# A gated cross-attention block: last output projection by halves, two transpositions and half a difference moved, a gate and a query copy later

## The diff under test

- The projection of the last tile (t = 3, in all steps but the last) is made in two halves of 256 output columns, the first into `s_bank[0]`, the second into `g_bank[1]`. Residual sum and statistics follow by halves, and epsilon is added on DVE in place of POOL.
- `x2_transposed(1)` moves from behind that projection into its second half, `x2_transposed(2)` one chunk ahead within query 3.
- The second half of the last tile's difference moves from DVE to POOL.
- `xk_low(1)` comes ahead of `gated(3)` on DVE; on ACT the copy of query 3 comes behind `xk_high(0)` and `xk_high(1)`.

```diff
@@ pool: norm
-                pool.wait_ge(mean_ready[which], 2 * n)
-                nc.gpsimd.tensor_tensor(ve[:, which, t:t + 1], mv[:, which, t, 1:2], eps[:, :], ALU.add).then_inc(var_eps_ready[which], 1)
-                pool.wait_ge(var_eps_ready[which], n)
+                summed = n if which == 0 else i * (TT - 1) + t + 1
+                if last:
+                    pool.wait_ge(var_last, i + 1)
+                else:
+                    pool.wait_ge(mean_ready[which], 2 * summed)
...
@@ pool: new, called behind difference(i, 2)
+            def difference_last(i):
+                pool.wait_ge(x2_ready, (i + 1) * TT)
+                pool.wait_ge(xk_mixed, i * C + 2)
+                nc.gpsimd.tensor_tensor(diff[:, 2:4, N - P:N], x2[:, 2:4, N - P + 1:N + 1], x2[:, 2:4, N - P:N],
+                                        ALU.subtract).then_inc(diff_last[1], 1)
@@ scalar: end of step
-                if pre:
-                    q_split(i + 1, 3, True, ffn)
-                for c in range(C):
-                    xk_high(i, c)
+                q_high(i + 1, 3, True)
+                xk_high(i, 0)
+                xk_high(i, 1)
+                q_copy(i + 1, 3, ffn)
+                xk_high(i, 2)
+                xk_high(i, 3)
@@ vector: new
+            def aggregate_last(i, values, first, second):
+                nc.vector.tensor_scalar(nm[:, 1, TT - 1:TT], first, second, -0.5, ALU.add, ALU.mult).then_inc(mean_last, 1)
+                nc.vector.bn_aggr(mv[:, 1, TT - 1, :], values).then_inc(aggregated, 1)
+                dve.wait_ge(aggregated, i + 1)
+                nc.vector.tensor_scalar(ve[:, 1, TT - 1:TT], mv[:, 1, TT - 1, 1:2], EPS, None, ALU.add).then_inc(var_last, 1)
+            def residual_last(i):
+                t = TT - 1
+                dve.wait_ge(x1_loaded[t], 16 * (i + 1))
+                for h in range(2):
+                    if h == 0:
+                        dve.wait_ge(wo_half, i + 1)
+                    else:
+                        dve.wait_ge(wo_done, i * TT + t + 1)
+                    nc.vector.tensor_tensor(x1[:, t, half(h)], WO_LAST[h][:, half(h)], x1[:, t, half(h)],
+                                            ALU.add).then_inc((x1_half, x1_ready)[h], 1)
...
+                    nc.vector.bn_stats(stats_last[:, h, :], x1[:, t, half(h)]).then_inc((bn_half, bn_ready[1])[h], 1)
...
@@ vector: end of step
-                residual(i, 3)
+                residual_last(i)
                 norm2_last(i)
-                difference_last(i, 0)
+                difference_last(i)
                 mix_k(i, 0)
-                difference_last(i, 1)
                 mix_k(i, 1)
                 xk_low(i, 0)
+                xk_low(i, 1)
                 if ffn:
                     gated(i - 1, TT - 1, V_BANK[TT - 1])
-                xk_low(i, 1)
                 mix_k(i, 2)
@@ tensor: maxima
+                if not first and r == 4:
+                    pe.wait_ge(x1_half, i)
@@ tensor: project
-                product(WO_BANK[t][:, :], lambda s, c: buf3[:, s, c, cols(t)], lambda m, c: WoT[:, m, c, :], C, whole).then_inc(wo_done, 1)
+                if t < TT - 1 or not pre:
+                    product(WO_BANK[t][:, :], lambda s, c: buf3[:, s, c, cols(t)], lambda m, c: WoT[:, m, c, :], C, whole).then_inc(wo_done, 1)
+                else:
+                    pe.wait_ge(reduced, (i + 1) * MAX_UNITS + 13)
+                    for h in range(2):
+                        product(WO_LAST[h][:, half(h)], lambda s, c: buf3[:, s, c, cols(t)], lambda m, c: WoT[:, m, c, half(h)],
+                                C, before if h else None).then_inc((wo_half, wo_done)[h], 1)
@@ tensor: end of step
-                    project(i, 3, pre)
-                    x2_transposed(i, 1)
+                    project(i, 3, pre, at(2, lambda: x2_transposed(i, 1)))
                     pe.wait_ge(x1_ready, i * TT + 3)
-                    query(i + 1, 3, True, at(3, lambda: x2_transposed(i, 2)))
-
+                    query(i + 1, 3, True, at(2, lambda: x2_transposed(i, 2)))
                     x2_transposed(i, 3)
```

More of the change, by code:

```diff
@@ L106, in flamingo_block @@
         stats = sb("stats", [P, 2, TT, 6], F32)
+        stats_last = sb("stats_last", [P, 2, 6], F32)
         mv = sb("mv", [P, 2, TT, 2], F32)
@@ L186, in flamingo_block @@
         xn2_last, x2_half = sem("xn2_last"), sem("x2_half")
+        wo_half, x1_half, bn_half, mean_last, aggregated, var_last = (
+            sem(n) for n in ("wo_half", "x1_half", "bn_half", "mean_last", "aggregated", "var_last"))
         diff_last = [sem("diff_last01"), sem("diff_last23")]
@@ L220, in flamingo_block @@
         X2_END = [o_bank, d_bank, d_bank, d_bank]
+        WO_LAST = [s_bank[0], g_bank[1]]
         Q_BANK = [g_bank[n] for n in (1, 0, 1, 0)]
@@ L507, in norm @@
                 last = which == 1 and t == TT - 1
-                pool.wait_ge(mean_ready[which], 2 * n)
-                nc.gpsimd.tensor_tensor(ve[:, which, t:t + 1], mv[:, which, t, 1:2], eps[:, :], ALU.add).then_inc(var_eps_ready[which], 1)
-                pool.wait_ge(var_eps_ready[which], n)
+                summed = n if which == 0 else i * (TT - 1) + t + 1
[3 more added lines that the diff above has]
+                    pool.wait_ge(mean_ready[which], 2 * summed)
+                    nc.gpsimd.tensor_tensor(ve[:, which, t:t + 1], mv[:, which, t, 1:2], eps[:, :], ALU.add).then_inc(var_eps_ready[which], 1)
+                    pool.wait_ge(var_eps_ready[which], summed)
                 nc.gpsimd.tensor_tensor(rstd[:, which, t:t + 1], ve[:, which, t:t + 1], minus_half[:, :], ALU.pow).then_inc(rstd_ready[which], 1)
@@ L1118, in moments2 @@
                 moments(1, i, t, x1[:, t, :])
+            def aggregate_last(i, values, first, second):
[13 more added lines that the diff above has]
+                                            ALU.add).then_inc((x1_half, x1_ready)[h], 1)
+                    if h == 0:
+                        dve.wait_ge(x1_half, i + 1)
+                    else:
+                        dve.wait_ge(x1_ready, i * TT + t + 1)
+                    nc.vector.bn_stats(stats_last[:, h, :], x1[:, t, half(h)]).then_inc((bn_half, bn_ready[1])[h], 1)
+                dve.wait_ge(bn_half, i + 1)
+                dve.wait_ge(bn_ready[1], i * TT + t + 1)
+                aggregate_last(i, stats_last[:, :, :], stats_last[:, 0, 1:2], stats_last[:, 1, 1:2])
             def norm2_last(i):
@@ L1125, in norm2_last, with difference_last @@
                                         ALU.subtract, ALU.mult).then_inc(xn2_last, 1)
[L1127 to L1135, removed]
+            def difference_last(i):
+                dve.wait_ge(x2_half, i + 1)
+                nc.vector.tensor_tensor(diff[:, 0:2, N - P:N], x2[:, 0:2, N - P + 1:N + 1], x2[:, 0:2, N - P:N],
+                                        ALU.subtract).then_inc(diff_last[0], 1)
             def keep_carry(i):
@@ L1142, in mix_k @@
             def mix_k(i, c):
+                if c == 0:
+                    dve.wait_ge(diff_ready, (i + 1) * (TT - 1))
+                elif c == 1:
+                    dve.wait_ge(x2_ready, (i + 1) * TT)
                 if c % 2 == 0:
@@ L1335, in _ @@
             end_k_low(0, 3)
-            moments2(LAST, 3)
+            dve.wait_ge(x1_ready, BLOCKS * TT)
+            nc.vector.bn_stats(stats[:, 1, TT - 1, :], x1[:, TT - 1, :]).then_inc(bn_ready[1], 1)
+            dve.wait_ge(bn_ready[1], BLOCKS * TT)
+            aggregate_last(LAST, stats[:, 1, TT - 1, :], stats[:, 1, TT - 1, 1:2], stats[:, 1, TT - 1, 4:5])
             end_r_mix(0, 0)
@@ L1412, in xT, with maxima @@
                 transposed(xT_bank[t], [xa[:, t, cols(c)] for c in range(C)]).then_inc(xT_done, 1)
-            def maxima(i, r):
+            def maxima(i, r, first=False):
                 if r == 0:
@@ L1594, in _ @@
             maxima(0, 3)
-            keys_or_values(G, at(3, lambda: maxima(0, 4)))
+            keys_or_values(G, at(3, lambda: maxima(0, 4, True)))
             def step(i, ffn, pre):
```

## The program it belongs to

```python
# x: (4, 2048, 512) f32, ctx: (4, 154, 512) f32, all weights 512 x 512
h = layernorm(x)
Q, K, V = heads16(h @ Wq.T), heads16(ctx @ Wk.T), heads16(ctx @ Wv.T)
x = x + tanh(g_xattn) * (softmax(Q @ K.T / sqrt(32)) @ V) @ Wo.T
h = layernorm(x)
prev = shift_tokens_by_one(h)                 # zeros at the first token of a batch
xr = mu_r * h + (1 - mu_r) * prev
xk = mu_k * h + (1 - mu_k) * prev
x = x + tanh(g_ffn) * sigmoid(xr @ W_r.T) * (relu(xk @ W_k.T) ** 2 @ W_v.T)
```

## The kernel as it stood

| what | value |
|---|---|
| time, median of 3 | 1367.74 us |
| the profiled execution's own time | 1367.35 us |
| its span in the profile | 1365.6 us |
| PE (matmul) busy | 1329.3 us, 97% |
| DVE busy | 1045.7 us, 77% |
| ACT busy | 779.3 us, 57% |
| POOL busy | 653.6 us, 48% |
| granted TensorE clock | 0.996 of full speed |
| chain that ended last | PE 80%, ACT 9%, DVE 8%, issue 3% |

### One profiled run, no edit

How to read it: one execution, slowest core, us unless ns; L and a number is a source line. 1 busy time by engine, 2 the same in 40 slices (tenths; PEclk the granted TensorE clock), 3 DMA queues, 4 the chain that set the end, 5 groups by cost and what they waited for, 6 DMA issues and landing times.

```text
span 1365.6 us, 28478 instructions
## 1 busy us (share of the span) xinstructions
PE 1329.3 (97%) x9596; PEld 983.7 (72%) x9596; DVE 1045.7 (77%) x1952; ACT 779.3 (57%) x1457; POOL 653.6 (48%) x844
## 2 busy tenths in 40 slices
PE   6999999999999999999999999999999999999998
PEld 5667677777767677776777767677776767767777
DVE  6777778787886878778787887878788687877763
ACT  7745737466374655737466473655737465573633
POOL 7524445454444545445454445545445554444434
PEclk9999999999999999999999999999999999999999
DMA  9421322424123242312424222242312324221111
GB/s 308 153 58 47 89 51 77 115 54 123 47 83 76 61 130 54 97 43 77 112 54 130 56 78 66 61 130 54 115 34 79 102 54 138 54 85 53 32 48 39
DMA packets 160731, 113.25 MB, mean 83 GB/s; under 512 B 107456, under 2 KB 122304, under 8 KB 160704
## 3 DMA queue, kind: packets, MB, share of 16 engines
q1 hardware_dynamic: 160704, 112.91, 29.0%
HBM read 72.43 MB, written 35.39 MB: 79 GB/s over the span
## 4 chain that ended last, share of the span: by engine, by line
PE 80%; ACT 9%; DVE 8%; issue 3%; DMA 0%; SPq 0%; ACTq 0%; DVEq 0%
PE g_bank L1366 39%; PE g_bank L1547 7%; PE o_bank L1494 7%; PE g_bank L1450 6%; PE s_bank L1468 4%; PE d_bank L1500 4%; ACT s_bank L780 3%; ACT pq L779 3%; PE s_bank L1426 3%; PE s_bank L1478 2%; DVE buf L987 2%; DVE o_bank L1147 2%; ACT buf L672 1%; PE o_bank L1372 1%; DVE d_bank L1147 1%
## 5 line engine op out<-in xcount | busy, mean ns | idle before, releaser
L1080 DVE TENSOR_TENSOR pq<-s_bank,pq 128x512 f16<-128x512 f32 x320 | 219.8, 687 | 76.5 <-ACT s_bank L780 75.3
L1076 DVE TENSOR_REDUCE mm<-s_bank 128x3 f32<-128x462 f32 (+1 forms) x384 | 198.6, 576 | 76.3 <-PE s_bank L1426 76.3
L779 ACT ACTIVATE pq<-s_bank 128x512 f16<-128x512 f32 x320 | 192.5, 601 | 108.2 <-PE s_bank L1472 108.2
L1547 PE MATMUL g_bank<-buf,WkT 128*128 128x512 f32 x720 | 189.8, 410 | 5.9 <-DVE buf L987 4.8
L780 ACT ACTIVATE s_bank<-s_bank 128x512 f32<-128x512 f32 x320 | 194.8, 609 | 0.0
L1366 PE MATMUL g_bank<-WoT,buf 128*128 128x512 f32 x768 | 193.5, 401 | 0.0
L1366 PE MATMUL g_bank<-WrT,buf 128*128 128x512 f32 x744 | 184.0, 396 | 0.0
L1366 PE MATMUL g_bank<-WvT,buf 128*128 128x512 f32 x708 | 174.4, 395 | 0.0
L1366 PEld LDWEIGHTS g_bank<-WrT,buf 128*128 128x128 f32 x744 | 137.2, 188 | 39.6 <-issue 10.8
L1547 PEld LDWEIGHTS g_bank<-buf,WkT 128*128 128x128 f32 x720 | 131.4, 191 | 47.3 <-DVE buf L987 13.9
L1366 PEld LDWEIGHTS g_bank<-WoT,buf 128*128 128x128 f32 x768 | 140.6, 188 | 32.7
(11 more groups left out here) (174 smaller groups left out, 2253.3 us busy)
## 6 DMA issues: line engine op xcount, KB each, us to landing
xa<-in_x SPq DMA_DIRECT2D x64, 256.0 KB, 4.3
x<-in_x SPq DMA_DIRECT2D x64, 256.0 KB, 2.8
xt_scratch<-xa SPq DMA_DIRECT2D x28, 512.0 KB, 3.1
xnT_loaded<-xt_scratch SPq DMA_DIRECT2D x112, 128.0 KB, 3.1
out<-x SPq DMA_DIRECT2D x48, 256.0 KB, 2.5
place<-x SPq DMA_DIRECT2D x16, 256.0 KB, 2.4
out<-place SPq DMA_DIRECT2D x16, 256.0 KB, 2.0
k_all<-k_scratch SPq DMA_DIRECT2D x15, 256.0 KB, 3.3
```

The lines of the kernel that those rows point to most:

```text
L779: nc.scalar.activation(pq[:, n, HI, :], bank[:, :], ACT.Exp, scale=SCALE).then_inc(p_hi, 1)
L1076: nc.vector.reduce_max(maxima, scores, AX.X).then_inc(reduced, 1)
L1080: nc.vector.tensor_tensor(pq[:, n, LO, :], score_bank[5 * g + n][:, :], pq[:, n, HI, :], ALU.subtract).then_inc(p_lo, 1)
L1547: ins = nc.tensor.matmul(K_BANK[c][:, :], WkT2[:, s, e, cols(c)], buf3[:, m, e, :], start=(e, n) == (0, 0), stop=(e, n) == (C - 1, len(PRO ...
```

## A guess before measuring

PE, busy 97% of the span, was taken to bound the kernel. Per block 0 at the first start of `ffn_k` and about 0.25 us by the second, times 14 steps, 3.5 us, gave 1364.2 us, range 1358.5 to 1369.5.

## Timing with the edit

New time over old: 0.9966, so close to no change.

The changed kernel took 1363.43 us, the median of six runs (1361.91 to 1364.5). The kernel before took 1368.97 us in the six runs beside it (1363.78 to 1371.62), three of them the runs told above. The ratio is 0.9966, with a 95% interval of 0.9951 to 0.9981. A second set, taken with one of the experiments, gave 1363.29 us against 1365.91, ratio 0.9979 (0.9966 to 0.9992). So the change makes the kernel 0.2 to 0.3% faster, with intervals that reach from 0.1 to 0.5%.

The account below looks back on a forecast made before the run.

Parts of the forecast that it names:

- PE has the same columns in halves: Last projection on PE: the change keeps PE's columns the same, 24 matmuls of 256 for 12 of 512.
- The fourth transposition's wait goes: End of a step on PE: the wait for the normalised tile, some 0.15 us, should vanish.
- The half difference off DVE brings the parts 0.3 to 0.4 us earlier: DVE ahead of the second mixture: 0.42 us leaves the chain, so the parts come 0.3 to 0.4 us earlier.
- The second wait of `ffn_k` goes: `ffn_k`'s second wait for a low part of a mixture should go; about 0.25 us won per block.
- The first start of `ffn_k` stays where it was: `ffn_k` needs query's copy out of its bank, free only near 771.15, as late as its start before (771.10); 0 won.
- The sum: Per block: 0 at `ffn_k`'s first start, about 0.25 us by the second; times 14 steps, 3.5 us.
- The other side: Late copy costs 0.3 us more each step, DVE's extra small instructions eat the rest: 1372 us; slower by over 0.5%: 0.06.

## Afterwards

### Why the prediction was right, and where its terms were off

The main cause: the change takes about 0.21 us out of each of 14 steps, 81.46 to 81.25 us, at PE's short waits at the end of a step. In an undisturbed execution the 14 steps fell from 1140.3 to 1137.9 us, 2.4 us, and in the runs beside it the kernel fell from 1365.91 to 1363.29 us, 2.6 us. The rest of a span, the part ahead of those steps aside, stayed at 97.7 to 97.8 us in all eight traces.

The stretch that the change touches, cut at four starts on PE: the third output projection; the value product, which follows the fourth (last) transposition; `ffn_k`, the first feed-forward product, 24 matmuls; and the next product behind these. Medians of 13 steps of one trace each, in us:

| kernel | projection to value product | value product to `ffn_k` | `ffn_k` to next product | sum |
|---|---|---|---|---|
| before | 10.31 | 3.64 | 6.21 | 20.16 |
| changed (second trace) | 10.18 | 3.93 | 5.82 | 19.94 |
| changed, query copy put back | 10.18 | 3.43 | 6.32 | 19.94 |
| changed, copy and gate put back | 10.18 | 3.43 | 6.20 | 19.81 |
| before, with all but the halves | 10.31 | 3.92 | 5.83 | 20.07 |
| changed, difference, gate and low part put back | 10.18 | 4.25 | 5.79 | 20.22 |

The sums differ as the steps do, so the gain lies in this stretch: 0.13 us at the transposition and 0.39 us inside `ffn_k`, less 0.29 us by which `ffn_k` starts later.

- **The time.** 1364.2 us was forecast, within 1358.5 to 1369.5, and 1363.43 was measured. The forecast saved 3.5 us; the two sets saved 5.5 and 2.6 us. The 5.5 is more than the mechanism gives: the kernel before happened to run slow there (1368.97 in six runs, 1366.61 and 1365.91 in 55 others). So the closeness of the total is in part luck, and the range, which holds the time of the kernel before as well, was no sharp test.
- **PE has the same columns in halves.** Right: in the changed kernel the projection from its start at 758.22 to the query's at 761.57, with one transposition in it, took 3.35 us; before, projection and transposition took 3.22 us (760.42 to 763.64). So the half products and their extra switch cost 0.13 us at that place at most, and this had not been counted; by the fourth transposition it was won back (9.83 us from the third projection's start, against 9.89).
- **The fourth transposition's wait goes.** Right. The halves, with the two moved transpositions, are worth 0.13 us a step: with all but them in place a step took 81.38 us, with them 81.25, and the table shows the 0.13 us ahead of the value product. The 0.15 us forecast was the right size.
- **The half difference off DVE brings the parts 0.3 to 0.4 us earlier.** Right for the second mixture: its high part began 2.70 us behind the value product's start, against 3.02 before. With the difference, gate and low part put back as they were, `ffn_k` began 0.33 us later and a step took 81.53 us, which is longer than before; the kernel was 0.17% slower than before. That later start is the difference's own, as gate and low part stand behind the second mixture. The third low part, for which `ffn_k` waited a second time, gained less: it ended 6.65 us behind the value product's start, against 6.80 before, 0.15 us earlier.
- **The second wait of `ffn_k` goes.** It went, and was worth 0.38 us (5.83 us to the next product in the step read, against 6.21), but not for the reason given alone. The third low part came 0.15 us earlier, and `ffn_k` itself began 0.29 us later and so met it when it was ready. An estimate: twelve matmuls at 0.243 us take 2.92 us, so with the old start 3.64 us behind the value product `ffn_k` would have needed the part at 6.56 and got it at 6.65, and 0.09 us of the wait would have stayed. Where copy and gate were put back and `ffn_k` began 0.21 us earlier than before, the pause was back at its old size (6.20 us). The forecast's 0.25 us stood for this wait without a working, above the 0.16 us that the trace showed for it.
- **The first start of `ffn_k` stays where it was.** This step failed by 0.18 us: from the third projection's start it took 14.11 us, against 13.93 before. The moment when the query's copy frees the bank was forecast well (the forecast's 771.15 is 13.98 us behind the projection's start, and 13.97 was measured), although its own figures, 770.0 + 0.60 + 0.62, add up to 771.22. What was left out is the distance from the end of the copy to the first matmul, 0.14 us (768.94 to 769.08); before, the low part that ended last lay only 0.05 us ahead of it (771.05 to 771.10). With the copy out of the way `ffn_k` follows the maxima, PE's work before it, by 0.50 us (768.45 to 768.95 in the kernel with copy and gate put back).
- **A term that was missing.** A second operation was moved onto the same path: the fourth gate, a DVE operation that reads the bank of the second column group, and the new order puts it behind a low part. With the copy alone back in its old place nothing was won (81.25 us a step), since the gate then stopped PE after three matmuls; with both back a step took 81.10 us and the kernel 1361.18 us.
- **The sum.** 0.38 - 0.18 gives the 0.20 us measured in the step read, where 0.25 had been forecast. It came near because two misses cancel for the greater part: the second wait was worth 0.13 us more than forecast, and the first start lost 0.18 us that had been put at nothing. Some of this is one effect, as the later start removed what was left of the second wait.
- **The other side.** The late copy was named as the danger, at 0.3 us a step and with DVE's added small instructions as its helper. With the late gate it costs 0.15 us, and only with the difference on DVE did it turn the sum.

The Trainium skill, page "Perfetto Trace Analysis", section "Optimization Strategy", says to find the gaps of the engine in question and the semaphore or semaphores on which it waits there. The traces bear out why more than one may have to be looked for: with the named releaser (the copy) removed the next one (the gate) came up, 0.28 us shown, and the step kept its length.

### What to carry to other kernels

When an engine is 97% busy, measure one period of the loop between two rows of the same kind: 0.2 us in 81 stands out there, where whole runs of the same kernel differ by several us. Before moving an operation back, ask what reads or frees the bank or buffer that the bottleneck needs next, for every operation moved: here two late releases hid one another, and putting back the one that the profile names showed nothing, while both together were worth 0.15 us a step. When a wait disappears, look whether the data came earlier or the engine came later. A change of several parts can hold a part that costs: the kernel without the two reorderings was the fastest measured (1361.18 us).

### What the runs showed of the hardware

The spread of whole runs goes with PE's granted clock, and the traces place the difference early: from 140 us on every slice of 20 us has 1.00 in all eight traces, and the lower ones (0.83 to 0.99) lie between 80 and 140 us, at the first step, and in three traces also ahead of 40 us. In the first step PE waits for longer than in the loop: in the changed kernel's second trace it sat idle 1.33 us and 1.77 us, one shortly after the other, before the first `ffn_k`, and the mean granted clock was 0.78 in the slice from 110 to 120 us and 0.88 in the next, which means part of the time at 1.2 GHz and the rest at 2.4. The 24 matmuls behind it took 8.3 us; in the loop they take 5.83. In the first trace, behind the same two idle stretches, the same matmuls took 7.3 us. Near 82 us, behind idle stretches of 1.16, 0.37 and 0.28 us, the kernel before fell to the lower clock in one execution (12 matmuls of the attention sum in 1.25 us, 0.65 us in the other) and not in the other (slice from 80 to 90 us: mean 0.83 against 1.00). In the loop PE's waits are 0.5 us at most as a rule. Among the 35 runs of the kernel before in one set, the 11 with a mean granted clock of 0.999 or more had a median of 1363.98 us and the 9 with 0.996 or less 1368.47 us, so runs that differ in it differ by 4.5 us, more than the change brings.

The Trainium skill, page "TensorE: Matmul & The Clock Gate", section "What's actually happening", says that the array falls to 1.2 GHz after idleness and goes back with activity, and that where the change falls varies from run to run. The traces agree: the same idle stretches (1.16 or 1.17, 0.37 and 0.28 us) were followed by the lower clock in one execution of the kernel before and not in the other.

A second surprise was that 24 matmuls of 256 columns cost nearly what 12 of 512 do: in the changed kernel the first half's 12 took from 758.22 to 759.72, 1.50 us, 0.125 us each, and the 24 of 512 columns in `ffn_k` took 0.243 us each (5.83 us).
